# Deformable sampling on TensorE: placing and clamping two units ahead instead of one

## The edit

`ps_x` becomes a pair of banks; the second takes the place of `ps_def`, which one product of the setup had used. `ps_y` stays one bank. `clamp_x` and `weight_y` get three buffers instead of two. Every engine handles placing, clamps and y weights of unit s + 2 at the head of unit s, where it handled those of unit s + 1, and units 0 and 1 before the first. The list of steps lets a unit in once the scene of the unit two further on is prepared.

```diff
@@ steps_in_order
-        scene = BATCHES[UNITS[min(units + 1, len(UNITS) - 1)][0]][0]
+        scene = BATCHES[UNITS[min(units + AHEAD, len(UNITS) - 1)][0]][0]
@@ 
+AHEAD = 2
@@ build
-        early = sb("early", [128, 15 * NMAX + 2 * BCOLS * C])
-        clamp_x = early[:, 0:4 * NMAX].rearrange("p (s k n) -> p s k n", s=2, k=2)
-        weight_y = early[:, 4 * NMAX:8 * NMAX].rearrange("p (s j n) -> p s j n", s=2, j=2)
+        early = sb("early", [128, 19 * NMAX + 2 * BCOLS * C])
+        clamp_x = early[:, 0:6 * NMAX].rearrange("p (s k n) -> p s k n", s=AHEAD + 1, k=2)
+        weight_y = early[:, 6 * NMAX:12 * NMAX].rearrange("p (s j n) -> p s j n", s=AHEAD + 1, j=2)
...
-        ps_x, ps_y, ps_acc = (ctx.enter_context(nc.psum_tensor(n, [128, 512], F32))
-                              for n in ("ps_x", "ps_y", "ps_acc"))
-        ps_def = ctx.enter_context(nc.psum_tensor("ps_def", [128, 32], F32))
+        *ps_x, ps_y, ps_acc = (ctx.enter_context(nc.psum_tensor(n, [128, 512], F32))
+                               for n in ("ps_x0", "ps_x1", "ps_y", "ps_acc"))
@@ TensorE: place(s, axis)
-                    wait(pe, clamp_a_ready, s)
-                    wait(pe, clamp_b_ready, s)
-                    nc.tensor.matmul(ps_x[:, 0:size], x_sel[:, tap * 128:(tap + 1) * 128], px,
+                    wait(pe, clamp_a_ready, s - 1)
+                    wait(pe, clamp_b_ready, s - 1)
+                    nc.tensor.matmul(ps_x[s % 2][:, 0:size], x_sel[:, tap * 128:(tap + 1) * 128], px,
                                      start=True, stop=True).then_inc(px_full, 1)
                 else:
                     wait(pe, relu_ready, 2 * s)
@@ TensorE: unit(s)
-                    place(s, 0)
-                    place(s, 1)
+                    for n in range(AHEAD):
+                        place(n, 0)
+                        place(n, 1)
                 pe.wait_ge(tab_ready, 2 * scene + 2)
-                if s + 1 < len(UNITS):
-                    place(s + 1, 0)
+                if s + AHEAD < len(UNITS):
+                    place(s + AHEAD, 0)
...
                     if j == 0:
-                        if s + 1 < len(UNITS):
-                            place(s + 1, 1)
+                        if s + AHEAD < len(UNITS):
+                            place(s + AHEAD, 1)
@@ ScalarE: steps_of(s)
-                wait(act, summed, s - 1)
+                wait(act, summed, s - AHEAD)
@@ ScalarE: unit(s)
                 if s == 0:
-                    steps_of(s)
-                if s + 1 < len(UNITS):
-                    steps_of(s + 1)
+                    for n in range(AHEAD):
+                        steps_of(n)
+                if s + AHEAD < len(UNITS):
+                    steps_of(s + AHEAD)
@@ VectorE: unit(s)
                 if s == 0:
-                    clamp(s)
-                if s + 1 < len(UNITS):
-                    clamp(s + 1)
+                    for n in range(AHEAD):
+                        clamp(n)
+                if s + AHEAD < len(UNITS):
+                    clamp(s + AHEAD)
```

More of the change, by code:

```diff
@@ L250, in build @@
         tab = sb("tab", [128, len(SCENES), 2, NC])
-        early = sb("early", [128, 15 * NMAX + 2 * BCOLS * C])
-        clamp_x = early[:, 0:4 * NMAX].rearrange("p (s k n) -> p s k n", s=2, k=2)
-        weight_y = early[:, 4 * NMAX:8 * NMAX].rearrange("p (s j n) -> p s j n", s=2, j=2)
-        sums = early[:, 8 * NMAX:14 * NMAX].rearrange("p (g n) -> p g n", g=2 * ROUND)
-        samp_t = early[:, 14 * NMAX:15 * NMAX]
-        samp_s = early[0:H, 15 * NMAX:].rearrange("p (i n) -> p i n", i=2)
+        early = sb("early", [128, 19 * NMAX + 2 * BCOLS * C])
+        clamp_x = early[:, 0:6 * NMAX].rearrange("p (s k n) -> p s k n", s=AHEAD + 1, k=2)
+        weight_y = early[:, 6 * NMAX:12 * NMAX].rearrange("p (s j n) -> p s j n", s=AHEAD + 1, j=2)
+        sums = early[:, 12 * NMAX:18 * NMAX].rearrange("p (g n) -> p g n", g=2 * ROUND)
+        samp_t = early[:, 18 * NMAX:19 * NMAX]
+        samp_s = early[0:H, 19 * NMAX:].rearrange("p (i n) -> p i n", i=2)
         US = max(6 * ROW + PAIRS * NB * 32 * C + KW * PB * ZP + OFILLS * 4 * PH + NB * ROW,
@@ L597, in _ @@
             pe.wait_ge(setup_dve, 1)
-            nc.tensor.matmul(ps_def[:, 0:1], ones[:, :], small[:, 0:1], start=True, stop=True)\
+            nc.tensor.matmul(ps_x[1][:, 0:1], ones[:, :], small[:, 0:1], start=True, stop=True)\
                 .then_inc(setup_sum, 1)
@@ L838, in unit @@
                     nc.tensor.matmul(bank[:, 0:size], tab[:, scene, 0, j * 128:(j + 1) * 128],
-                                     clamp_x[:, s % 2, 0, 0:size], start=True, stop=False)
+                                     clamp_x[:, s % (AHEAD + 1), 0, 0:size], start=True, stop=False)
                     pe.wait_ge(clamp_b_ready, s + 1)
                     nc.tensor.matmul(bank[:, 0:size], tab[:, scene, 1, j * 128:(j + 1) * 128],
-                                     clamp_x[:, s % 2, 1, 0:size], start=False, stop=True)\
+                                     clamp_x[:, s % (AHEAD + 1), 1, 0:size], start=False, stop=True)\
                         .then_inc(ring_full[n % RING], 1)
                     if j == 0:
-                        if s + 1 < len(UNITS):
-                            place(s + 1, 1)
+                        if s + AHEAD < len(UNITS):
+                            place(s + AHEAD, 1)
                         if s and s % ROUND == 0:
@@ L1039, in steps_of @@
                 act.wait_ge(clamp_a_ready, s + 1)
-                steps = clamp_x[:, s % 2, 1, 0:size]
-                link(nc.scalar.activation(steps, ps_x[:, 0:size], ACT.Relu, bias=y_bias[:, 2:3], scale=-1.0))
+                steps = clamp_x[:, s % (AHEAD + 1), 1, 0:size]
+                link(nc.scalar.activation(steps, ps_x[s % 2][:, 0:size], ACT.Relu, bias=y_bias[:, 2:3], scale=-1.0))
                 nc.scalar.activation(steps, steps, ACT.Relu, bias=ones[:, 0:1], scale=-1.0).then_inc(clamp_b_ready, 1)
                 act.wait_ge(py_full, s + 1)
-                wait(act, summed, s - 1)
+                wait(act, summed, s - AHEAD)
                 for j in range(2):
-                    nc.scalar.activation(weight_y[:, s % 2, j, 0:size], ps_y[:, 0:size], ACT.Relu,
+                    nc.scalar.activation(weight_y[:, s % (AHEAD + 1), j, 0:size], ps_y[:, 0:size], ACT.Relu,
                                          bias=y_bias[:, j:j + 1]).then_inc(relu_ready, 1)
@@ L1120, in batch_norm @@
                 dve.wait_ge(setup_sum, 1)
-                step(v.tensor_scalar(bn_scale[:, :], ps_def[:, 0:1], small[:, 4:5],
+                step(v.tensor_scalar(bn_scale[:, :], ps_x[1][:, 0:1], small[:, 4:5],
                                      1.0 / (B * C * C * TAPS) / LEVELS, ALU.mult, ALU.mult))
@@ L1360, in clamp @@
                 dve.wait_ge(px_full, s + 1)
-                v.tensor_scalar(clamp_x[:, s % 2, 0, 0:size], ps_x[:, 0:size], 0.0, 1.0, ALU.max, ALU.min)\
+                v.tensor_scalar(clamp_x[:, s % (AHEAD + 1), 0, 0:size], ps_x[s % 2][:, 0:size], 0.0, 1.0, ALU.max, ALU.min)\
                     .then_inc(clamp_a_ready, 1)
@@ L1376, in unit @@
                     bank = full(dve, n)
-                    rows = weight_y[:, s % 2, j, 0:size]
+                    rows = weight_y[:, s % (AHEAD + 1), j, 0:size]
                     v.scalar_tensor_tensor(rows, rows, 1.0, bank[:, 0:size], ALU.min, ALU.mult)\
@@ L1383, in unit @@
                 wait(dve, folded, group - 1)
-                v.tensor_tensor(sums[:, group % 2 * ROUND + s % ROUND, 0:size], weight_y[:, s % 2, 0, 0:size],
-                                weight_y[:, s % 2, 1, 0:size], ALU.add).then_inc(summed, 1)
+                v.tensor_tensor(sums[:, group % 2 * ROUND + s % ROUND, 0:size], weight_y[:, s % (AHEAD + 1), 0, 0:size],
+                                weight_y[:, s % (AHEAD + 1), 1, 0:size], ALU.add).then_inc(summed, 1)
             program(stage, unit=unit)
```

## What the kernel has to compute

```python
# B=32, C=32, H=W=56
x = x + relu(bn(conv3x3(quant4(gn(x)), binarized_w)))
xf = rfft2(gn(x)); amp = abs(xf); pha = angle(xf)              # 56 x 29 each
amp3, pha3 = deform_conv(amp, ...), deform_conv(pha, ...)      # 9 taps, learned offsets
amp1, pha1 = conv1x1(amp), conv1x1(pha)
out_c = (amp1*cos(pha3) + amp3*cos(pha1) + 3*eps) + 1j*(amp3*sin(pha1) + amp1*sin(pha3) + 2*eps)
x = x + conv5x5(abs(irfft2(out_c))) + b0

def deform_conv(x, wp, bp, wc):
    p = grid + conv3x3(x, wp) + bp            # a fractional position (px, py) for each pixel and tap
    ...                                       # clipped to the padded map
    xo = bilinear(x, px, py)                  # four corners, weights (1-|px-q|)*(1-|py-q|)
    return conv(xo, wc)                       # 9 taps x 32 channels
```

## Baseline

| what | value |
|---|---|
| median of 3 executions | 1526.46 us (1523.54 to 1529.48) |
| profiled execution, its own time | 1525.51 us |
| span of its slowest core, core 1 | 1523.7 us |
| spans of the other cores | 1516.9 to 1522.2 us |
| TensorE (PE) busy | 1285.9 us, 84% |
| VectorE (DVE) busy | 910.4 us, 60% |
| ScalarE (ACT) busy | 817.5 us, 54% |
| mean granted TensorE clock, share of full speed | 0.947 |

### Profiler output for the unedited kernel

The page is one execution under the profiler, slowest core; times in us unless marked ns, Lnnn a source line. Parts: engine busy times, 40 slices in busy tenths (PEclk is TensorE's granted clock), DMA queues, the critical chain, the costliest instruction groups (busy, mean ns, idle before and its releaser), DMA issues. The chain is left out here.

```text
span 1523.7 us, 17619 instructions; the slowest of 8 cores (1516.9 to 1523.7 us)
## 1 busy us (share of the span) xinstructions
PE 1285.9 (84%) x5766; PEld 659.0 (43%) x5766; DVE 910.4 (60%) x1580; ACT 817.5 (54%) x1484; POOL 16.5 (1%) x19
## 2 busy tenths in 40 slices
PE   3773997787889999977675989999999599999958
PEld 2741443333445455433332444555444244444434
DVE  6536457777775454677774566556356456565652
ACT  2443664546566566545544565566266356666632
POOL 2000000000001000000000000000000000000000
PEclk9786999999999999999998999999999899999978
DMA  5200000000000000000002000000000200000000
GB/s 134 85 11 7 1 13 9 9 2 8 2 2 3 1 13 3 13 9 8 9 2 62 13 3 2 2 3 2 22 2 2 55 2 2 2 2 4 2 13 22
DMA packets 18051, 21.41 MB, mean 14 GB/s; under 512 B 10110, under 2 KB 15026, under 8 KB 17836
## 3 DMA queue, kind: packets, MB, share of 16 engines
q1 hardware_dynamic: 17964, 20.29, 5.2%
HBM read 10.03 MB, written 8.14 MB: 12 GB/s over the span
## 5 line engine op out<-in xcount | busy, mean ns | idle before, releaser
L1378 DVE SCALAR_TENSOR_TENSOR early<-early,ring 128x392 f32<-128x392 f32 (+1 forms) x576 | 327.0, 575 | 350.9 <-PE ring L841 290.1
L838 PE MATMUL ring<-early,tab 128*128 128x392 f32 (+1 forms) x1152 | 514.9, 529 | 0.0
L841 PE MATMUL ring<-early,tab 128*128 128x392 f32 (+1 forms) x1152 | 498.5, 515 | 0.0
L1041 ACT ACTIVATE early<-ps_x,y_bias 128x392 f32<-128x392 f32 (+1 forms) x288 | 172.5, 599 | 485.8 <-DVE early L1361 483.7
L1047 ACT ACTIVATE early<-ps_y,y_bias 128x392 f32<-128x392 f32 (+1 forms) x576 | 308.4, 585 | 6.1 <-PE ps_y L795 5.9
L841 PEld LDWEIGHTS ring<-early,tab 128*128 128x128 f32 x1152 | 222.7, 193 | 182.5 <-issue 63.5
L838 PEld LDWEIGHTS ring<-early,tab 128*128 128x128 f32 x1152 | 200.1, 194 | 134.4 <-issue 127.8
L791 PE MATMUL ps_x<-field,x_sel_p 82*128 82x392 bf16 (+1 forms) x288 | 98.5, 342 | 175.2 <-ACT early L1042 150.1
L1361 DVE TENSOR_SCALAR early<-ps_x 128x392 f32<-128x392 f32 (+1 forms) x288 | 165.7, 575 | 48.5 <-PE ps_x L791 41.0
L1042 ACT ACTIVATE early<-early,ones 128x392 f32<-128x392 f32 (+1 forms) x288 | 182.3, 633 | 9.4
L1384 DVE TENSOR_TENSOR early<-early 128x392 f32<-128x392 f32 (+1 forms) x288 | 167.8, 582 | 26.5 <-DVE early L1378 0.4
(11 more groups left out here) (165 smaller groups left out, 752.9 us busy)
## 6 DMA issues: line engine op xcount, KB each, us to landing
field<-pieces_s SPq DMA_DIRECT2D x32, 57.1 KB
point_d<-u SPq DMA_DIRECT2D x4, 406.0 KB, 3.1
u<-point_d SPq DMA_DIRECT2D x4, 406.0 KB
u<-samp_d SPq DMA_DIRECT2D x8, 203.0 KB
u<-in_x SPq DMA_DIRECT2D x2, 784.0 KB, 7.9
x_d<-u SPq DMA_DIRECT2D x1, 1568.0 KB, 8.3
u<-x_d SPq DMA_DIRECT2D x4, 392.0 KB, 6.1
out<-u SPq DMA_DIRECT2D x16, 98.0 KB, 2.2
```

Source lines behind the costliest of these rows:

```text
L838: nc.tensor.matmul(bank[:, 0:size], tab[:, scene, 0, j * 128:(j + 1) * 128], clamp_x[:, s % 2, 0, 0:size], start=True, stop=False)
L841: nc.tensor.matmul(bank[:, 0:size], tab[:, scene, 1, j * 128:(j + 1) * 128], clamp_x[:, s % 2, 1, 0:size], start=False, stop=True)\
L1041: link(nc.scalar.activation(steps, ps_x[:, 0:size], ACT.Relu, bias=y_bias[:, 2:3], scale=-1.0))
L1378: v.scalar_tensor_tensor(rows, rows, 1.0, bank[:, 0:size], ALU.min, ALU.mult)\
```

## Expected

TensorE was taken as the fullest sampling engine, with VectorE and ScalarE setting the pace among scene pieces. Of 108 waits (150.1 us), 36 x 0.56 = 20 us were to go, giving 1506 us, between 1488 and 1523.

## On the chip

New time over old: 0.9688, so faster.

The changed kernel takes 1477.62 us (median of 4 executions, 1476.47 to 1481.82), against 1525.55 us for the kernel before. The ratio is 0.9688, with a 95% interval of 0.966 to 0.9715, so about 48 us or 3.1% are gone. In some executions the cores of one die or both show a lower granted clock and take longer; the ratios, and the waits that are compared here, come from the other executions alone.

A forecast was written before the change was run, and what follows sets the result against it.

The forecast's parts named there:

- not a whole unit of lead: TensorE's y placing, mid-unit: single ps_y bank ties it to the same VectorE clamp, so the gate moves only head to middle.
- 0.56 us for each wait that pays: TensorE's y placing, among scene pieces: could stand at 709.43 instead of 709.99, 0.56 us sooner; 60 us ceiling at all 108.
- only a third of the waits pay, 36 x 0.56 = 20 us: TensorE's 108 waits at the x placing: among pieces only the first of a row gains; about a third pay, 20 us.
- About 0.5 us in 20 to be had without pieces: Stretch without pieces (1400 to 1420): TensorE is busy 19.51 of 20, so about 0.5 us in 20 can be gained.
- the long waits stay but for half a microsecond: TensorE's long waits, 24.4 and 12.3 us: they stay, shortened only by half a microsecond.
- The way to the other side: Middle gate holds back ready second table products: 0.1 us on each of 288 units, about 1555 us; chance of slower 0.04.

## Looking back

### Why the prediction had the mechanism right and the size wrong

**The main cause.** The second x bank lets TensorE place x and do the first table products of unit s without the clamps that VectorE makes in its unit s - 1. That moved TensorE's gate, the instruction at which it waits, from the head to the middle of the unit, and the whole 48 us hang on it (1525.55 to 1477.62 us, ratio 0.9688). With one x bank put back and everything else of the change left in, the kernel took 1523.8 us beside 1521.8 us for the kernel before (ratio 1.0002, 0.9976 to 1.0028). That the bank would do nothing without the third clamp buffer and the second unit ahead is read from the program and was not measured.

**That it is not a whole unit of lead: right.** The prediction said that the single y bank keeps the lead to half a unit, since the y placing in the middle of unit s waits for y weights that ScalarE makes behind the same clamp of VectorE. The trace shows it: 108 waits of 150.1 us at the x placing became 70 waits of 111.5 us at the y placing. Three positions of the gate give an order:

- y placing at the head of the unit: 1588.9 us (one execution)
- in the middle, as the change has it: 1477.6 us
- at the end: 1453.1 us

With the y weights made ahead of the second clamp on ScalarE, the wait at the y placing was 7.0 us and the time 1433.5 us.

*Perfetto Trace Analysis* of the Trainium skill, section "Optimization Strategy", says that a gap which comes back regularly on the engine that should be full can mean too few buffers for the next tile; the run with one x bank agrees, with the 48 us hanging on one bank. *PSUM — Partial Sum Buffer* of the Trainium skill, section "PSUM: the matmul accumulator", says that there are eight banks. The kernel declares eight (ring 4, x 2, y 1, sums 1), so it has no ninth for y, and the order of the activations was a way that needs none.

**0.56 us for each wait that pays: about right, as an average of two kinds.** VectorE's end of every third unit, one folding group, can be compared between the two traces. Of 96 groups 53 gained between 0.35 and 0.85 us, 29.3 us in sum, which is 29.3 / 53 = 0.55 us each. These are groups and not waits, some hold two or three waits, and the band was laid around the forecast, so the mean alone proves little. What carries it is that the gains lie in two clumps. Without pieces it is about 0.45 us in group after group; the recorded wait there was 0.25 us and it is gone altogether, so its own length was the limit and not the half unit. Among the pieces of units 45 to 65 it is 0.65 us in group after group, where TensorE still waits, but half a unit later.

**That only a third of the waits pay, 36 x 0.56 = 20 us: wrong.** This is the step that failed. In place of 36 waits there were 53 groups that gained the plain half microsecond, and 10 more that gained above 0.85 us, 18.9 us in sum; the other 33 gained 1.8 us together. By stretches, the two with scene and phase pieces (units 18 to 72 and 99 to 135) held 32 + 27 = 59 of the waits and gained 12.0 + 6.9 = 18.9 us, which is 0.32 us for each wait, so somewhat over half of them paid (18.9 / 0.56 = 34). The other three stretches held 46 waits and gained 30.4 us, 0.66 us for each, so there nearly all must have paid, and some more than the half microsecond.

I had read the stretches with pieces as paced by VectorE and ScalarE alone, since TensorE was busy 12.62 us of 20 there. But an idle TensorE does not say that nobody waits for TensorE. In these two stretches VectorE did wait for table products in the kernel before (waits in 232.0 to 484.8 us, then in 618.4 to 819.8 us):

```profile
DVE early L1378 <- PE ring L841: 36.7, 36, 2.2
...
DVE early L1378 <- PE ring L841: 21.7, 21, 3.3
```

and less so in the kernel after, over the same units (232.6 to 473.4 us, then 606.2 to 800.7 us):

```profile
DVE early L1381 <- PE ring L842: 27.5, 23, 3.4
...
DVE early L1381 <- PE ring L842: 13.2, 11, 2.9
```

That is 58.4 us against 40.7, 17.7 us less, about the 18.9 us that these two stretches gained. The two engines waited for each other in turn. My reading of it is that a light unit of VectorE let it catch up with TensorE and the next heavy piece held TensorE again, so that the half microsecond was gained once in each such turn and not once for a long row of pieces. That VectorE's own work did not set the pace there is shown by the run with the y weights made first on ScalarE: the same stretches fell by a further 12.9 and 8.2 us. In that run it was VectorE's waits for ScalarE that fell, from 38.6 to 18.1 us, so what was left to gain among the pieces hung on ScalarE, which the prediction had named for nearly all of it.

**About 0.5 us in 20 to be had without pieces: too low.** The last stretch, units 198 to 287 with almost no pieces, gained 18.9 us of 345.4, which is 1.1 us in 20. TensorE's recorded waits for ScalarE fell there only from 23.5 to 13.1 us. The other 8.0 us are busy time of TensorE, 320.76 to 312.72 us with 1204 and 1202 matmuls. One part of that can be read: the recorded length of a pair of table products, 0.82 us, is longer than the 0.66 us after which the next matmul starts when nothing holds it, so behind such a pair the first 0.16 us of a wait are counted as busy. A turn of units without pieces in the kernel before:

```profile
1310.38 0.82 PE L841 MATMUL ring<-early,tab 128*128 128x392 f32 x2
1311.46 0.33 PE L791 MATMUL ps_x<-field,x_sel_p 82*128 82x392 bf16 x1 [0.25 <-ACT early L1042]
```

and of the kernel after:

```profile
1279.33 0.82 PE L842 MATMUL ring<-early,tab 128*128 128x392 f32 x2
...
1279.99 0.35 PE L795 MATMUL ps_y<-field,x_sel_p 82*128 82x448 bf16 x1
```

Without a wait the next matmul starts 1279.99 - 1279.33 = 0.66 us after the pair. With the wait it started 1311.46 - 1310.38 = 1.08 us after it, which is 0.42 us late, where the idle column says 0.25. The 0.17 us between them are that overlap. With 38 waits fewer in the whole kernel it makes about 38 x 0.16 = 6 of the 10.1 us by which the busy time fell, as an estimate. I had taken the idle share as all that could be gained. Another part is the clock, told below. What the rest of the busy time and the gains of the 10 large groups come from was not separated further.

**That the long waits stay but for half a microsecond: right for one of two.** The wait for the field is 24.4 us in both kernels. The longest for ScalarE went from 12.3 to 10.5 us, which is 1.8 us less.

**The way to the other side did not come.** A middle gate that holds back ready table products might have made it slower. It does hold them back, as 1.97 us ahead of a y placing among scene pieces shows, but in sum the middle gate recorded 111.5 us of waits against 150.1 us at the head.

### What to carry to other kernels

When one more PSUM bank or buffer is added, write down for each engine, in its program order, the last event that its next instruction still hangs on. The lead that is gained ends at the first single buffer left in that order, and turning round two independent steps on the engine between can be worth as much as the buffer (here another 44 us by the medians of 1477.6 and 1433.5 us). And do not write a wait off because the engine that has it is idle for much of the stretch: look whether the engine at its other end waits back there. Here 59 waits in such stretches gave 0.32 us each, where nearly nothing had been expected of most of them.

### What the runs showed of the hardware

The recorded idle time of TensorE can understate what a wait costs. One wait of the kernel before, behind a pair of table products of 392 columns, was 0.42 us by the starts of its matmuls (1.08 us against 0.66 without a wait) and 0.25 us by the idle column.

After a long idle stretch TensorE ran at half of its clock. Pairs of table products of 448 columns in the kernel before, around 1200 us and once more around 1220 us:

```profile
1200.37 0.53 PE L791 MATMUL ps_x<-field,x_sel_p 82*128 82x448 bf16 x1 [12.28 <-ACT early L1042]
1200.69 1.70 PE L838 MATMUL ring<-early,tab 128*128 128x448 f32 x2
...
1206.67 0.92 PE L838 MATMUL ring<-early,tab 128*128 128x448 f32 x2
...
1218.21 0.35 PE L791 MATMUL ps_x<-field,x_sel_p 82*128 82x448 bf16 x1 [2.88 <-ACT early L1042]
...
1220.64 1.70 PE L838 MATMUL ring<-early,tab 128*128 128x448 f32 x2
```

and in the kernel after:

```profile
1167.36 0.55 PE L795 MATMUL ps_y<-field,x_sel_p 82*128 82x448 bf16 x1 [10.54 <-ACT early L1048]
1167.71 1.70 PE L839 MATMUL ring<-early,tab 128*128 128x448 f32 x2
...
1173.69 0.92 PE L839 MATMUL ring<-early,tab 128*128 128x448 f32 x2
```

A pair took 1.70 us at a granted clock of 0.50, the lower level (1.2 GHz), and 0.92 us at 1.00, the upper (2.4 GHz). In the kernel before, the clock fell a second time in that stretch, around the wait of 2.88 us. In the kernel after, the wait that answers to it was 1.92 us, and the clock did not fall again there. The group from unit 222 to 225 gained 3.2 us, the second most of all, and that is not a gain of the gate alone: three pairs in it took 1.31, 1.70 and 1.33 us in the kernel before, 4.34 - 3 x 0.92 = 1.6 us more than at the upper level. *TensorE: Matmul & The Clock Gate* of the Trainium skill, section "What's actually happening", says that the throttled state is the default and that activity lifts it; the rows agree for the long stretches of idleness, 12.28 and 10.54 us. Over the whole span the mean granted clock was the same, 0.947 and 0.945, so the clock as a whole does not explain the 48 us.
